# Projections of two batches moved from the front into the cross steps of twelve attention groups

**Trace summary.** The page is one execution under the profiler, slowest core; times in us unless marked ns, Lnnn a source line. Parts: engine busy times, 40 slices in busy tenths (PEclk is TensorE's granted clock), DMA queues, the critical chain, the costliest instruction groups (busy, mean ns, idle before and its releaser), DMA issues. The chain is left out here.

```text
span 1008.9 us, 16713 instructions
## 1 busy us (share of the span) xinstructions
PE 919.1 (91%) x5163; PEld 478.1 (47%) x5164; DVE 628.9 (62%) x1257; ACT 478.0 (47%) x1006; POOL 277.3 (27%) x494
## 2 busy tenths in 40 slices
PE   6899999999999999999999999957658999999994
PEld 3455444444344444444444444326654666665662
DVE  5657777878788889888888798207651223323321
ACT  3522166767676777776767677752202111111110
POOL 7000022123212221222122212213003554554542
PEclk9999969999999999999999999878558999999997
DMA  8699833254335442553345324014101222232221
GB/s 291 214 311 295 312 130 70 75 131 94 70 93 116 95 102 68 130 115 66 99 94 119 81 69 114 2 59 155 63 0 32 47 47 42 42 47 47 42 46 17
DMA packets 65012, 101.99 MB, mean 101 GB/s; under 512 B 12048, under 2 KB 39440, under 8 KB 63920
## 3 DMA queue, kind: packets, MB, share of 16 engines
q1 hardware_dynamic: 55184, 90.09, 32.5%
q0 software_dynamic: 9760, 11.05, 6.8%
HBM read 63.72 MB, written 36.83 MB: 100 GB/s over the span
## 5 line engine op out<-in xcount | busy, mean ns | idle before, releaser
L684 DVE TENSOR_REDUCE neg_max<-ps_max 128x1 f32<-128x512 f32 (+3 forms) x768 | 428.7, 617 | 60.5 <-PE ps_max L785 32.8
L634 ACT ACTIVATE probs<-ps_bank 128x512 f32<-128x512 f32 (+3 forms) x768 | 363.4, 552 | 147.2 <-PE ps_bank L892 91.8
L791 PE MATMUL ps_max<-k_cross,q_cross 48*128 48x512 f32 x512 | 207.4, 467 | 12.7 <-DVE neg_max L684 1.3
L909 PE MATMUL ps_sum<-probs,values 128*32 128x512 f32 (+3 forms) x1536 | 191.9, 574 | 0.1
L892 PE MATMUL ps_bank<-q_cross,k_cross 50*128 50x512 f32 x512 | 170.8, 445 | 0.9 <-issue 0.6
L1588 PE MATMUL ps_gate<-w_gate,xT_e 128*128 x312 | 150.3, 605 | 1.1 <-ACT xT_e L1545 1.1
L892 PEld LDWEIGHTS ps_bank<-q_cross,k_cross 50*128 50x128 f32 x512 | 86.1, 190 | 92.1 <-ACT probs L634 70.0
L791 PEld LDWEIGHTS ps_max<-k_cross,q_cross 48*128 48x128 f32 x512 | 88.0, 188 | 77.7 <-DVE neg_max L684 65.9
L1548 ACT ACTIVATE gelu<-ps_gate 128x512 f32<-128x512 f32 x39 | 23.3, 597 | 182.5 <-PE ps_gate L1588 182.5
L1566 DVE TENSOR_SCALAR y_out<-ps_y,slot_weight 128x256 f32<-128x256 f32 x39 | 18.9, 484 | 123.5 <-PE ps_y L1604 123.5
L776 PE MATMUL ps_max<-k_self,q_self 48*128 48x128 f32 (+3 forms) x256 | 83.5, 378 | 6.2 <-DVE neg_max L684 2.8
(11 more groups left out here) (206 smaller groups left out, 952.9 us busy)
## 6 DMA issues: line engine op xcount, KB each, us to landing
k_cross<-scr_kc SPq DMA_DIRECT2D x96, 128.0 KB, 4.6
w_gate<-in_gating_w SPq DMA_DIRECT2D x8, 1024.0 KB, 4.6
q_self<-scr_q SPq DMA_DIRECT2D x96, 64.0 KB, 2.2
k_self<-scr_k SPq DMA_DIRECT2D x96, 64.0 KB, 2.2
q_cross<-scr_qc SPq DMA_DIRECT2D x96, 64.0 KB, 2.2
values_in<-scr_v SPq DMA_DIRECT2D x16, 384.0 KB, 6.5
scr_kc<-w_gate SPq DMA_DIRECT2D x8, 512.0 KB, 5.7
scr_kc<-w_down SPq DMA_DIRECT2D x8, 512.0 KB, 6.0
```

What stands on the lines that cost most here:

```text
L634: act.activation(probs[step % PROBS][:, head_at(step, i), off:T], bank("score", n, step * GH + i)[:, off:T], ACT.Exp, scale=SCALE)\
L684: dve.tensor_reduce(neg_max[kind][:, c, at:at + 1], scores, AX.X, ALU.max, negate=True).then_inc(max_done, 1)
L791: pe.matmul(take_max_bank("unit", n, u, c)[:, :], rounded(q_cross[n % 2][rows, h % LH, t * P:(t + 1) * P]), rounded(k_cross[n % 2][rows, h ...
L909: ins = pe.matmul(ps_sum[h * VW:(h + 1) * VW, cols], values[slot][:, step, h * VW:(h + 1) * VW], probs[step % PROBS][:, h, cols], start=fi ...
```

**Old kernel.**

| | before |
|---|---|
| median of three runs | 1006.71 us (1006.5 to 1015.42) |
| the profiled execution | 1010.67 us, span 1008.9 us |
| TensorE matmul busy | 919.1 us (91%) |
| VectorE busy | 628.9 us (62%) |
| ScalarE busy | 478.0 us (47%) |
| GpSimd busy | 277.3 us (27%) |
| DMA | 101.99 MB, mean 101 GB/s |

**Computes.**

```
xn = layernorm(x)                                   # (4, 512, 256)
q, k, v = heads(xn@Wq+bq), heads(xn@Wk+bk), heads(xn@Wv+bv)
y  = softmax(causal(q k^T / 4)) v
qc, kc, vc = heads(xn@Wcq+bcq), heads(ctx@Wck+bck), heads(ctx@Wcv+bcv)   # ctx (4, 1024, 128)
y += softmax(qc kc^T / 4) vc
x  = x + y@Wp + bp
x  = x + experts(layernorm(x))                      # top 2 of 8 experts, hidden 512
```

**Modification.** Batches 2 and 3 leave the front; batch 1 stays there, spread thinner among the units of the maxima. Their 32 jobs are cut into 96 grains, each a matmul of 256 columns (of one k-chunk where there are two). One grain stands behind the third pair of matmuls of each cross step of groups 0 to 11. The grains of a job gather in a PSUM bank of their own, which is taken from the four score banks. ScalarE copies a finished job to SBUF (with the bias, for the split jobs), and GpSimd makes the rounded part and the remainder, or adds the bias to values. The stores are issued among the loads of the groups, and the expert weights of the upper half are loaded in groups 12 and 13.

```
-CHUNKS_OF_JOB = {"q": CH, "k": CH, "qc": CH, "kc": 1}
+CHUNKS_OF_JOB = {"q": 2 * CH, "k": 2 * CH, "qc": 2 * CH, "kc": 2}
...
-    beside = [j for b in range(1, B) for m in range(2) for j in half_of_batch(b, m)]
+    beside = half_of_batch(1, 0) + half_of_batch(1, 1)
     for u in range(2 * SELF_UNITS):
         items.append(("max", u))
-        for _ in range(1 + u % 2):
+        if u < SELF_UNITS and u % 3 == 2 or u >= SELF_UNITS and u % 3 != 0:
             items.append(beside.pop(0))
...
+FILL = [job for b in range(B) for m in range(2) for job in half_of_batch(b, m) if job not in FRONT_JOBS]
+STAGED = FRONT_JOBS + FILL
...
+FILL_I = 2
+_places = [(n, step) for n in range(NG) for step in range(KS, STEPS)]
+_chunks = [(f, c) for f, job in enumerate(FILL) for c in range(chunks_of_job(job))]
+FILL_CHUNK = dict(zip(_places, _chunks))
...
-BANKS = 4
+BANKS = 3
...
+        ps_fill = ctx.enter_context(nc.psum_tensor("ps_fill", [P, T], F32))
...
             for n in range(NG - 2):
+                if n:
+                    store_fill(n - 1, (8, 9, 10, 11))
...
+                store_fill(n, (4, 5, 6, 7))
                 reached_apart(sp, scores_ready, (n * STEPS + STEPS) * GH, sp_passed)
...
+            def split_fill(n, steps):          # GpSimd
...
+                    reached_apart(pool, fill_copied, f + 1, pool_passed)
+                    slot_free(pool, at, pool_passed)
+                    if job[0] == "split":
+                        hi, lo = parts[SLOT_OF[at]][:, 0, :], parts[SLOT_OF[at]][:, 1, :]
+                        pool.tensor_copy(rounded(hi), raw[f % RAWS][:, :]).then_inc(fill_step, 1)
+                        pool.wait_ge(fill_step, sum(j[0] == "split" for j in FILL[:f + 1]))
+                        pool.tensor_tensor(rounded(lo), raw[f % RAWS][:, :], hi, ALU.subtract).then_inc(fill_split, 1)
...
                 if nxt:
                     split_maxima(0, n + 1)
+                    split_fill(n, (4, 5, 6, 7))
                     send_rows(0, n + 1, 1 - slot)
+                    split_fill(n, (8, 9))
                     place_values(n + 1, 1 - slot, k + (slot == 1))
+                    split_fill(n, (10, 11))
                     split_maxima(1, n + 1)
...
+                        if i == FILL_I and (n, step) in FILL_DONE:      # ScalarE, behind the exponential
+                            copy_fill(FILL_DONE[n, step])
...
+            def fill(f, c):                    # TensorE
+                if c == 0:
+                    inputs_loaded(FILL[f])
+                    reached(pe, fill_copied, f)
+                ins = project(FILL[f], ps_fill, c)
+                if c == chunks_of_job(FILL[f]) - 1:
+                    ins.then_inc(fill_ready, 1)
...
                     behind = (step - LAG) % STEPS
+                    if (n, step) in FILL_CHUNK and i == FILL_I:
+                        fill(*FILL_CHUNK[n, step])
```

More of the change, by code:

```diff
@@ L152, in chunks_of_job @@
         return CHUNKS_OF_JOB[job[2]]
-    return 1 if job[2] >= KS else CH
+    return 2 if job[2] >= KS else 2 * CH
 def half_of_batch(b, m):
@@ L171, in front_items @@
              split_job(0, "qc", 1), ("load_ctx", 2), ("turn", 3, 0), ("turn", 3, 1)]
-    beside = [j for b in range(1, B) for m in range(2) for j in half_of_batch(b, m)]
+    beside = half_of_batch(1, 0) + half_of_batch(1, 1)
     for u in range(2 * SELF_UNITS):
         items.append(("max", u))
-        for _ in range(1 + u % 2):
+        if u < SELF_UNITS and u % 3 == 2 or u >= SELF_UNITS and u % 3 != 0:
             items.append(beside.pop(0))
-            if items[-1] == split_job(1, "kc", 1, 1):
-                items.append(("load_ctx", 3))
         if u == 5:
@@ L182, in front_items @@
             items += [("rows", 0, 0), ("load_cross", 1)]
-    assert not beside
-    return items
+    return items + beside + [("load_ctx", 3)]
 LN_STEPS = 2 * QT + ROOT_STEPS
@@ L211 @@
 FRONT_JOBS = [it for it in FRONT if it[0] in ("split", "value")]
-STAGED = FRONT_JOBS
+FILL = [job for b in range(B) for m in range(2) for job in half_of_batch(b, m) if job not in FRONT_JOBS]
+STAGED = FRONT_JOBS + FILL
 STAGED_AT = {job: at for at, job in enumerate(STAGED)}
 SLOTS = 8
+NF = len(FRONT_JOBS)
+SLOT_OF = [at % SLOTS if at < NF else (at - NF) % (SLOTS // 2) * 2 for at in range(len(STAGED))]
+RAWS = 2
+FILL_I = 2
+_places = [(n, step) for n in range(NG) for step in range(KS, STEPS)]
+_chunks = [(f, c) for f, job in enumerate(FILL) for c in range(chunks_of_job(job))]
+FILL_CHUNK = dict(zip(_places, _chunks))
+FILL_DONE = {place: f for place, (f, c) in FILL_CHUNK.items() if c == chunks_of_job(FILL[f]) - 1}
+FILL_GROUPS = max(n for n, step in FILL_CHUNK) + 1
 def needed_by(n, kind):
@@ L336, in build_attention @@
         xnT.append(carve(w_gate, half, CH * T).rearrange("p (c t) -> p c t", c=CH))
+        high = SLOTS // 2
         parts = [carve(t, at, 2 * T).rearrange("p (s t) -> p s t", s=NSPLIT)
-                 for i in range(SLOTS // 2) for t, at in ((w_gate, half + (1 + i) * 2 * T), (w_down, i * 2 * T))]
-        ctx_in = [carve(w_gate, half + (1 + SLOTS // 2 + i) * 2 * T, TC) for i in range(2)]
-        assert (3 + SLOTS // 2) * 2 * T <= half and SLOTS // 2 * 2 * T <= low
+                 for i in range(high) for t, at in ((w_gate, half + (1 + i) * 2 * T), (w_down, i * 2 * T))]
+        raw = [carve(w_gate, half + (1 + high) * 2 * T + i * T, T) for i in range(RAWS)]
+        ctx_in = [carve(w_gate, half + (2 + high + i) * 2 * T, TC) for i in range(2)]
+        assert (4 + high) * 2 * T <= half and high * 2 * T <= low
         w_in = {n: carve(w_down, low + i * CH * C, CH * C).rearrange("p (c n) -> p c n", c=CH)
@@ L367, in build_attention @@
         ps_bank = [ctx.enter_context(nc.psum_tensor(f"ps_bank{i}", [P, T], F32)) for i in range(BANKS)]
+        ps_fill = ctx.enter_context(nc.psum_tensor("ps_fill", [P, T], F32))
         ps_sum = ctx.enter_context(nc.psum_tensor("ps_sum", [P, T], F32))
         def front_bank(item):
-            return ps_bank[FRONT_AT[item] % FRONT_BANKS]
+            return (ps_bank + [ps_fill])[FRONT_AT[item] % FRONT_BANKS]
         def bank(*job):
@@ L391, in build_attention @@
         staged_out = [sem(f"staged_out{i}") for i in range(SLOTS)]
+        fill_ready, fill_copied = sem("fill_ready"), sem("fill_copied")
+        fill_step, fill_split = sem("fill_step"), sem("fill_split")
         consts = sem("consts_b")
@@ L409, in slot_free @@
         def slot_free(eng, at, passed):
-            reached_apart(eng, staged_out[at % SLOTS], at // SLOTS * 16, passed)
+            reached_apart(eng, staged_out[SLOT_OF[at]], SLOT_OF[:at].count(SLOT_OF[at]) * 16, passed)
         def values_of(at):
-            return parts[at % SLOTS][:, 0, :].rearrange("p (g k f) -> p g k f", g=H // GH, k=2)
+            return parts[SLOT_OF[at]][:, 0, :].rearrange("p (g k f) -> p g k f", g=H // GH, k=2)
         def stored_through(eng, at, passed):
             for s in range(SLOTS):
-                reached_apart(eng, staged_out[s], sum(i % SLOTS == s for i in range(at + 1)) * 16, passed)
+                reached_apart(eng, staged_out[s], SLOT_OF[:at + 1].count(s) * 16, passed)
         def groups(eng, group):
@@ L452, in store @@
                 at = STAGED_AT[job]
-                if job[0] == "split":
+                if at >= NF:
+                    reached_apart(sp, fill_split, at - NF + 1, sp_passed)
+                elif job[0] == "split":
                     reached_apart(sp, lo_ready, nth(job) + 1, sp_passed)
@@ L460, in store @@
                     sp.dma_start(scr[dst][b, m * (P // D):(m + 1) * (P // D), :, :, cols].rearrange("h d p t -> (h d) p t"),
-                                 parts[at % SLOTS][:, :, :]).then_inc(staged_out[at % SLOTS], 16)
+                                 parts[SLOT_OF[at]][:, :, :]).then_inc(staged_out[SLOT_OF[at]], 16)
                 else:
@@ L464, in store @@
                     sp.dma_start(scr["v"][b, :, :, tile:tile + 2, :].rearrange("g p k f -> p g (k f)"),
-                                 values_of(at).rearrange("p g k f -> p g (k f)")).then_inc(staged_out[at % SLOTS], 16)
+                                 values_of(at).rearrange("p g k f -> p g (k f)")).then_inc(staged_out[SLOT_OF[at]], 16)
             def load_stacks(kind, n):
@@ L491, in load_weights, with store_fill @@
                 sp.dma_start(w[:, bass.ds(e * m, m)], a[name][:, bass.ds(e * m, m)]).then_inc(experts_loaded, 16)
+            def store_fill(n, steps):
+                for step in steps:
+                    if (n, step) in FILL_DONE:
+                        job = FILL[FILL_DONE[n, step]]
+                        store(job)
+                        begun.append(job)
             pieces = [(e, which) for e in range(E) for which in range(2)]
             for n in range(NG - 2):
+                if n:
+                    store_fill(n - 1, (8, 9, 10, 11))
                 reached_apart(sp, scores_ready, (n * STEPS + KS) * GH, sp_passed)
@@ L497, in _ @@
```

(87 more changed lines are left out.)

**Forecast.** The prediction took TensorE to bound both the work before the first group and the cross steps. Its terms summed as 1007 - 44 + 45 + 10 = 1018 us, taken as 1011 for partly hidden delay, range 990 to 1030.

**After the run.** Change in run time: +3.1%.

The changed kernel takes 1044.16 us (median of four runs, 1038.12 to 1053.93) for 1010.05 us before on the same chip: a ratio of 1.0313, with a 95% interval of 1.0227 to 1.04. The profiled execution took 1038.12 us, its span 1036.3 us for 1008.9.

The account below looks back on a forecast made before the run.

Parts of the forecast that it names:

- The largest chance: Whole kernel: slower by over 1%, chance 0.40; within 1% had 0.31 and faster by over 1% had 0.29.
- three score banks for four cost perhaps 2 us: Attention groups: one score bank fewer was put down as a small cost, perhaps 2 us in all.
- 44 saved: Before the first group: removing batches 2 and 3 takes 47.8 us off TensorE; with VectorE close behind, 44 us counted.
- 45 paid: Cross steps: 96 grains at 0.53 us aren't hidden and cost 51 us; fewer waits for VectorE leave 41 to 51, say 45.
- 8 at GpSimd: Group ends: GpSimd's cast and subtract before splitting the maxima delay TensorE's transpose near 0.7 us in 12 groups, 8 us.
- a delay that should be hidden: Group ends: part of GpSimd's delay should be hidden by work in the queues, taking the sum from 1018 to 1011.
- The way to the other side: Steps and group ends: grains fill TensorE's waits, GpSimd's delay stays hidden; 30 us paid, about 992; faster by over 1%: 0.29.

**Why the prediction was wrong.**

The forecast was 1011 us, within 990 to 1030; 1044 was measured. The largest chance was on slower, and slower came, but not for the reason given: that the direction came out was luck.

**The main cause is the score bank that the grains took.** The kernel before with three score banks for four, and no projection moved, took 1042.4 us for 1010.3: the whole loss of the change. The prediction's words were "three score banks for four cost perhaps 2 us"; this term was short by 30 us, and it is the step that failed. It stood without a row of the trace. In the middle groups it is not far off. There, with three banks, the fourth score of each cross step waits 0.29 us for an exponential, but a plain step stays at 2.73 us: VectorE's four maxima of the next group (2.49 us) and its wait of 0.25 us for a new score fill the step with three banks as with four. Only steps 0 and 8, in which a transpose takes one of the banks, grow, by 0.6 us in a group, some 9 us in 15 groups.

The last group has no next group and no maxima. There TensorE and ScalarE feed each other alone, and with three banks each waits for the other in every step. At full clock that is the smaller price: in the changed kernel steps 0 to 5 of the last group's twelve take 15.1 us with three banks, for 12.2 us with four, both at full clock. The larger price came with the clock. Behind such waits, 0.3 to 0.6 us of TensorE's time in each step, its granted clock fell to its lower level, half of the full one, and a cross step took 4.13 us for 2.17; of these 4.13 us TensorE was idle for only 0.32. In the four profiled executions with three banks in the last group the clock there was 0.58 to 0.74 and the same matmuls took 33 to 37 us; in the three with four banks it was 0.85 to 1.00 and they took 21 to 24. Giving the fourth bank back to the last group alone took the kernel with three banks from 32 us over the kernel before to 13; giving it back from group 12 on, when the grains are done, took the changed kernel from 34 us over it to 14. About half of the loss or more therefore lies in the last of 16 groups: 19 of 32 us by these runs.

In the profiled executions of the kernel before and of the same with three banks, the 31.5 us between the spans lie so: 14.2 in the last group, 8.4 in steps 0 and 8 of groups 1 to 14, 6.2 elsewhere in these groups, most of it in the four that ran in part at the lower clock (27 us of it, for 14 before), 4.3 behind the last group's steps, and 1.5 less ahead of group 1. That the missing bank lowers the clock in the middle groups too isn't shown: the changed kernel has three banks there and 14 us of low clock, as before.

The Trainium skill, "TensorE: Matmul & The Clock Gate", section "A second HAM failure mode: psum-queue depth-cycling", reports of a bf16 kernel that short idle spells of TensorE between groups of matmuls as it cycles through PSUM banks made its clock go back and forth. The last group agrees with it: with three banks and nothing moved the clock stood at its lower level in three stretches there, back at full between them, and with four banks in one or none. No run here holds the clock fixed, so that the waits bring the low clock is argued from these seven executions and not shown by itself.

**Moving the projections was neutral in itself, as far as these runs can tell.** The changed kernel and the unmoved one with three banks stand at 1.0313 and 1.0335 times the kernel before, and, with four banks in the last group in both, at 1.0129 and 1.0087, with intervals of 5 to 9 us to either side. All of this is with three banks in the groups that take the grains. The prediction's sum was 1018 us, with 44 saved for 45 paid, 8 at GpSimd and the 2 for the bank; 7 us were then taken off for a delay that should be hidden. Without the bank these terms add 9 us to the kernel before, which the intervals don't rule out; but one by one they didn't hold:

- The front gave 36.5 us, not 44. With the projections gone, TensorE waits 4.8 us there for VectorE's maxima, and the last jobs run at the lower clock; that clock lasted from 88.5 to 122.7 us, 34 us for 20.5 before, so by the first output of group 0 only 32 of the 36.5 were left.
- The grains cost 28 us, not 45: against three banks without grains the eight cross steps of a group are 2.33 us longer, 0.29 us per grain, ScalarE's copies included. With 64 of the 96 grains left out the kernel took 1030.0 us, some 0.22 us less for each. The forecast said that TensorE is busy for all of a cross step, so that a grain isn't hidden. That was read from the one step of a group that also holds a transpose; in a plain step TensorE was busy for 2.61 of 2.73 us, and with three banks for 2.45. So a plain step grows by 0.22 us though the grain takes 0.53: 2.45 and 0.53 are 2.98, near the 2.95 measured. The way to the other side, grains at 0.3 us each, was thus right about the grains.
- GpSimd's work ahead of the maxima lengthened step 0 by 0.73 us in eight groups and 0.25 in four (3.75 and 3.27 for 3.02), 6.8 us where 8 were forecast; so the delay wasn't hidden in the steps, as the 7 us taken off assumed. Splitting the maxima first took the delay out of every step 0, but the kernel then took 1051.6 us, at a lower clock, so what it is worth to the whole stays open.

**What to carry to other kernels.**

Price a PSUM bank that is given away at the place with the least other work, not at the typical step: look for the group in which the engine that fills the banks and the one that empties them have nothing else to do, here the last one. There a bank less made each engine wait for the other in every step, and TensorE's clock was lower in all four executions that had it so; the clock cost more than the waits. When a change takes a buffer from a loop and also moves work, run the loop with the buffer missing and nothing moved: here that one run explained the result.

**What was not expected of the hardware.**

A missing bank and the clock went together. With three banks the last 24 us of attention had a granted clock of 0.63, and with four the last 14 us had 0.94, for the same matmuls. Step by step, the waits at full clock cost less than the slower matmuls behind them (2.67 us at full clock, 4.13 at the lower).

A matmul added to a nearly full step cost less than its own time. In the kernel before TensorE was busy for 2.61 of the 2.73 us of a plain cross step, and a step of the same length with a transpose more showed it busy throughout; with three banks it was busy for 2.45 of 2.74, and a float32 matmul of 256 columns, 0.53 us in the front, then lengthened the step by 0.22 us. The profile models where a matmul ends, so TensorE's busy time alone doesn't tell how much room a step has.
